# Two head groups of projections moved ahead of the slot loop, with another order of the opening transfers

**Trace summary.** One profiled execution on the slowest core, in us unless ns is written; L12 is line 12 of the kernel. 1 busy time (PEld: TensorE's weight loads), 2 busy tenths in 40 slices (PEclk: granted clock), 3 DMA queues, 4 the chain that ended last, 5 costly groups with the idle time before them and its releaser, 6 DMA issues.

```text
span 1749.2 us, 30895 instructions
## 1 busy us (share of the span) xinstructions
PE 1672.3 (96%) x10626; PEld 1110.4 (63%) x10626; DVE 1264.9 (72%) x2785; ACT 974.2 (56%) x1939; POOL 1162.6 (66%) x964
## 2 busy tenths in 40 slices
PE   5999999999999889999998999999999999999998
PEld 4766666667666557877853556565565656656566
DVE  5677777777777657768876777868777686777745
ACT  4555565556655443434355666666566666666554
POOL 2556556566564555645466887878798787878774
PEclk9999999999999889999998999999999999999999
DMA  6556565565655464666535534525444353533210
GB/s 199 151 152 170 146 165 168 150 173 145 166 156 134 123 222 136 206 199 198 177 99 145 148 97 117 133 62 154 107 112 108 97 138 84 155 95 100 62 43 31
DMA packets 167272, 237.29 MB, mean 136 GB/s; under 512 B 22086, under 2 KB 73286, under 8 KB 167116
## 3 DMA queue, kind: packets, MB, share of 16 engines
q1 hardware_dynamic: 167116, 235.31, 48.5%
HBM read 91.57 MB, written 41.94 MB: 76 GB/s over the span
## 4 chain that ended last, share of the span: by engine, by line
PE 74%; POOL 9%; DMA 4%; issue 4%; DVE 4%; ACT 4%; SPq 1%; POOLq 0%; ACTq 0%; DVEq 0%
PE bank L1652 9%; PE bank L201 7%; POOL cross_added L1974 7%; PE bank L202 6%; PE bank L203 6%; PE bank L1522 5%; PE bank L305 5%; PE bank L1490 5%; PE bank L1461 5%; PE bank L356 4%; PE bank L369 4%; PE bank L1558 2%; PE bank L327 2%; PE bank L1536 1%; PE bank L900 1%
## 5 line engine op out<-in xcount | busy, mean ns | idle before, releaser
L1471 DVE TENSOR_REDUCE cross_negmax<-bank 128x1 f32<-128x512 f32 x512 | 338.9, 675 | 147.7 <-PE bank L1461 145.2
L1738 ACT ACTIVATE cpt<-bank 128x512 f32<-128x512 f32 x512 | 297.7, 596 | 143.2 <-PE bank L1490 139.2
L430 ACT ACTIVATE pt<-bank 128x256 f32<-128x256 f32 (+3 forms) x512 | 217.7, 445 | 243.1 <-PE bank L305 238.9
L548 DVE CUSTOM_DVE_ANT_0 bank<-bank,future 128x128 f32<-128x128 f32 (+3 forms) x512 | 244.6, 493 | 124.5 <-PE bank L356 120.5
L1974 POOL TENSOR_TENSOR cross_added<-cross_added,cpt 128x2048 f32<-128x2048 f32 x61 | 280.0, 4590 | 11.4 <-ACT cpt L1738 11.0
L1490 PE MATMUL bank<-cqk 98*128 98x512 f32 x512 | 225.6, 441 | 8.6 <-ACT cpt L1738 8.3
L618 POOL TENSOR_SCALAR_AFFINE_SELECT pt<-pt 128x512 f32<-128x512 f32 x128 | 81.1, 634 | 229.9 <-ACT pt L430 229.8
L1461 PE MATMUL bank<-cqk 96*128 96x512 f32 x512 | 211.5, 417 | 11.5 <-DVE cross_negmax L1471 8.9
L1974 POOL TENSOR_TENSOR cross_added<-cpt,cpt 128x2048 f32<-128x2048 f32 x32 | 146.7, 4583 | 82.7 <-ACT cpt L1738 82.7
L305 PE MATMUL bank<-qk 98*128 98x256 f32 (+2 forms) x512 | 180.3, 358 | 9.3 <-ACT pt L430 4.1
L356 PE MATMUL bank<-qk 96*128 96x256 f32 (+2 forms) x512 | 169.9, 336 | 4.5 <-DMA qk<-stage 4.5
(11 more groups left out here) (207 smaller groups left out, 3623.7 us busy)
## 6 DMA issues: line engine op xcount, KB each, us to landing
qk<-stage SPq DMA_DIRECT2D x384, 128.0 KB, 2.4
cqk<-cstage SPq DMA_DIRECT2D x384, 128.0 KB, 2.3
scratch_memory<-memory SPq DMA_DIRECT2D x32, 512.0 KB, 3.8
ma<-scratch_memory SPq DMA_DIRECT2D x32, 512.0 KB, 3.9
raw<-in_x_t SPq DMA_DIRECT2D x32, 256.0 KB, 3.0
v<-in_x SPq DMA_DIRECT2D x32, 256.0 KB, 3.3
scratch_y_ar<-y_ar SPq DMA_DIRECT2D x32, 256.0 KB, 2.4
my_ar<-scratch_y_ar SPq DMA_DIRECT2D x32, 256.0 KB, 4.5
```

The costliest lines, as they stand in the source:

```text
L548: dve.tensor_tensor_reduce(out=scores, in0=scores, in1=sh.future[:, SEQ - P * (qt + 1):SEQ], scale=-1.0, scalar=-NEG, op0=ALU.add, op1=ALU ...
L1471: dve.reduce_max(s.negmax[gm % 2][:, col:col + 1], max_bank(sh, m)[:, :], AX, negate=True).then_inc(s.dve_max, 1)
L1738: act.activation(s.pt[step % 3][:, j, :], sh.bank[2 + n % 2][:, :], ACT.Exp, scale=SCALE_CROSS).then_inc(s.act_exp, 1)
```

**Old kernel.**

- time, median of 3: 1753.45 us (1751.81 to 1754.72)
- profiled execution, its own time: 1750.89 us
- its span: 1749.2 us
- PE busy: 1672.3 us (96%)
- DVE, POOL, ACT busy: 1264.9 (72%), 1162.6 (66%), 974.2 us (56%)
- chain that ended last: PE 74%, POOL 9%, DMA 4%, issue 4%, DVE 4%, ACT 4%

**Task.**

```python
def attn(x, w_attn, b_attn, w_k2, b_k2, w_proj, b_proj):       # x is 8 x 512 x 512, 16 heads of 32
    q, k = split(x @ w_attn.T + b_attn); v = x                 # cut into heads
    p = softmax(where(causal, q @ k.T * scale, -inf))
    y_ar = p @ v
    e  = v[1:] - y_ar[:-1]
    qa = -leaky_relu(-q[1:] * scale, 0.02)
    ka = sigmoid((x[:-1] @ w_k2.T + b_k2) * scale * 0.02)
    y_ma = tril(qa @ ka.T) @ e
    return (y_ar + [0, y_ma]) @ w_proj.T + 2 * b_proj
x = layernorm(x + attn(x, ...))
x = layernorm(x + cross_attention(ctx, ctx, x, ...))
x = layernorm(x + experts(x, ...))                             # top 2 of 8, SiLU
```

**Change tried.** Each x chunk and its query weight chunk are issued one behind the other and count on one semaphore. The biases get a semaphore of their own, and the K2 weights no longer wait for the query weights to be split. TensorE projects all of group 0 (12 chunks) and Q of group 1 ahead of the loop, which now starts at slot -24; K of group 1 stands in slots -24 to -21. ScalarE and VectorE do the evictions that belong to these ahead of the loop too. The sync engine sends the first two heads of stack 0, the memory operands of group 0, then the other two heads, then stack 1.

```diff
-SELF_SLOTS = range(-3 * SLOTS, NS + SLOTS)
+SELF_SLOTS = range(-SELF_LEAD, NS + SLOTS)
+SECOND_KEYS = {-SELF_LEAD + c: GROUPS + c for c in range(GROUPS)}
+SECOND_HIGH, SECOND_LOW = -SELF_LEAD + GROUPS, -SELF_LEAD + GROUPS + 1
 def self_tensor(pe, s, second, third, cw, sh):
+    for i in range(3 * GROUPS):
+        self_project(pe, s, sh, 0, i)
+    for i in range(GROUPS):
+        self_project(pe, s, sh, 1, i)
...
             on, i = PROJECTED[kt, j]
-            if 0 <= g + on < NG:
+            if 1 <= g + on < NG and (g + on > 1 or i >= 2 * GROUPS):
                 self_project(pe, s, sh, g + on, i)
+        if n in SECOND_KEYS:
+            self_project(pe, s, sh, 1, SECOND_KEYS[n])
 def self_scalar(act, s, second, third, cw, sh):
     for c in range(GROUPS):
-        act.wait_ge(s.raw_landed[c], 16)
+        act.wait_ge(s.raw_landed[c], 32)
         act.activation(s.xt_hi[0][:, c, :], s.raw[c][:, :], ACT.Copy).then_inc(s.act_xt, 1)
-    for i in range(2 * GROUPS):
+        self_weight_high(act, s, c)
+    for i in range(GROUPS, 2 * GROUPS):
         self_weight_high(act, s, i)
     act.wait_ge(s.dve_bias, 2)
+    self_query_high(act, s, sh, 0)
+    self_weight_high(act, s, 2 * GROUPS)
+    self_weight_high(act, s, 2 * GROUPS + 1)
+    self_key_high(act, s, sh, 0)
+    self_weight_high(act, s, 2 * GROUPS + 2)
+    self_weight_high(act, s, 2 * GROUPS + 3)
+    self_second_tanh(act, s, sh, 0)
+    self_second_one(act, s, 0)
+    self_query_high(act, s, sh, 1)
+    self_x_high(act, s, GROUPS)
     for n in SELF_SLOTS:
...
+        if n == SECOND_HIGH:
+            self_key_high(act, s, sh, 1)
 def self_vector(dve, s, second, third, cw, sh):
...
-    for i in range(GROUPS):
-        self_weight_low(dve, s, i)
-    dve.wait_ge(s.act_w, GROUPS + 1)
+        self_weight_low(dve, s, c)
+    dve.wait_ge(s.bias_landed, 16 * 2)
...
     dve.wait_ge(s.dve_bias, 2)
+    self_query_low(dve, s, sh, 0)
+    self_query_memory(dve, s, sh, 0)
+    self_weight_low(dve, s, 2 * GROUPS)
+    self_weight_low(dve, s, 2 * GROUPS + 1)
+    self_key_low(dve, s, sh, 0)
+    self_weight_low(dve, s, 2 * GROUPS + 2)
+    self_weight_low(dve, s, 2 * GROUPS + 3)
+    self_query_low(dve, s, sh, 1)
     for n in SELF_SLOTS:
...
+        if n == SECOND_LOW:
+            self_key_low(dve, s, sh, 1)
+            self_query_memory(dve, s, sh, 1)
 def self_sync(sp, s, second, third, cw, sh):
     for c in range(GROUPS):
         sp.dma_start(s.raw[c][:, :], t["x_t"][0, tile_of(c), :]).then_inc(s.raw_landed[c], 16)
-    for i in range(3 * GROUPS):
-        which, c = WEIGHTS[i // GROUPS], i % GROUPS
...
-        if i == 2 * GROUPS:
-            sp.wait_ge(s.act_w, GROUPS)
-        sp.dma_start(s.pt[i // GROUPS][:, c, :], src).then_inc(s.w_landed[i // GROUPS % 2], 16)
...
+        self_load_weight(sp, s, c)
+    sp.dma_start(s.bias[:, 0:2 * GROUPS], t["b_attn"]).then_inc(s.bias_landed, 16)
+    sp.dma_start(s.bias[:, 2 * GROUPS:], t["b_k2"]).then_inc(s.bias_landed, 16)
+    for i in range(GROUPS, 3 * GROUPS):
+        self_load_weight(sp, s, i)
+    for x in (GROUPS, GROUPS + 1):
+        self_load_x(sp, s, x)
     for g in range(2):
         self_load_v(sp, s, g)
+    self_stack(sp, s, 0, range(0, 2))
+    self_store_memory(sp, s, 0)
+    self_stack(sp, s, 0, range(2, PER))
+    self_stack(sp, s, 1, range(PER))
+def self_load_weight(sp, s, i):
...
+    landed = s.raw_landed[c] if which == Q else s.w_landed[i // GROUPS - 1]
+    sp.dma_start(s.pt[i // GROUPS][:, c, :], src).then_inc(landed, 16)
+def self_stack(sp, s, d, heads):
+    sp.wait_ge(s.dve_k, d + 1)
+    sp.wait_ge(s.dve_q, 2 * d + 1)
+    if d >= 3:
+        sp.wait_ge(s.pe_st, SLOTS * (d - 2))
+    load_stack(sp, s.kq[d % 3], s.stage[d % 2], s.kq_landed[d % 3], heads)
```

More of the change, by code:

```diff
@@ L234, in __init__ @@
         self.raw_landed = [sem(f"raw_landed{c}") for c in range(GROUPS)]
-        self.w_landed = [sem(f"w_landed{i}") for i in range(2)]
+        self.w_landed = [sem(f"w_landed{i}") for i in (K, K2)]
+        self.bias_landed = sem("bias_landed")
         self.kq_landed = [[sem(f"qk_landed{r}_{j}") for j in range(PER)] for r in range(3)]
@@ L262 @@
 WEIGHTS = (Q, K, K2)
-LANDED = (16 * GROUPS, 16 * (GROUPS + 2), 16 * 2 * GROUPS)
 NORM = TILES + 1
-SELF_SLOTS = range(-3 * SLOTS, NS + SLOTS)
+SELF_SLOTS = range(-SELF_LEAD, NS + SLOTS)
+SECOND_KEYS = {-SELF_LEAD + c: GROUPS + c for c in range(GROUPS)}
+SECOND_HIGH, SECOND_LOW = -SELF_LEAD + GROUPS, -SELF_LEAD + GROUPS + 1
 ROUND_AT = {NS - 2: -1, NS: 0, NS + 7: 1, NS + 12: 2}
@@ L431, in self_scalar @@
                            scale=SCALE_SELF).then_inc(s.act_exp, 1)
[L432 to L443, removed]
+        if n == SECOND_HIGH:
+            self_key_high(act, s, sh, 1)
+        if kt == 0 and j == 1 and 2 <= g + 2 < NG:
+            self_key_high(act, s, sh, g + 2)
+        if kt == 1 and j == 2 and 1 <= g + 2 < NG:
+            self_second_tanh(act, s, sh, g + 2)
         if kt == 1 and j == 0 and 0 <= g - 1 < NG:
@@ L448, in self_scalar @@
             act.activation(s.y_raw[:, :], sh.bank[4][:, :], ACT.Copy).then_inc(s.act_raw, 1)
[L449 to L453, removed]
+        if kt == 2 and j == 0 and 1 <= g + 2 < NG:
+            self_second_one(act, s, g + 2)
         if kt == 2 and j == 1 and 0 <= g < NG:
@@ L465, in self_scalar @@
                            ACT.Copy).then_inc(s.act_sh, 1)
[L466 to L477, removed]
+        if kt == 3 and j == 1 and 2 <= g + 3 < NG:
+            self_query_high(act, s, sh, g + 3)
         if kt == 3 and j == 3 and GROUPS < g + 7 < NG:
@@ L480, in self_scalar, with self_query_high, self_key_high, self_second_tanh @@
     arrive(act, sh.self_done)
+def self_query_high(act, s, sh, d):
+    if d >= 2:
+        for j in range(PER):
+            act.wait_ge(s.kq_landed[(d - 2) % 3][j], 48 * ((d - 2) // 3 + 1))
+    act.wait_ge(s.pe_q, d + 1)
+    act.activation(s.stage[d % 2][:, 0, :].bitcast(F32R), sh.bank[7][:, :], ACT.Identity,
+                   bias=bias_column(s, Q, d)).then_inc(s.act_q, 1)
+    if d >= 1:
+        act.wait_ge(s.dve_q, 2 * d)
+    act.activation(s.relu[:, :], sh.bank[7][:, :], ACT.Relu, bias=s.bias_relu[:, d % GROUPS:d % GROUPS + 1],
+                   scale=-RELU).then_inc(s.act_q, 1)
+def self_key_high(act, s, sh, d):
+    act.wait_ge(s.pe_k, d + 1)
+    act.activation(s.stage[d % 2][:, 2, :].bitcast(F32R), sh.bank[6][:, :], ACT.Identity,
+                   bias=bias_column(s, K, d)).then_inc(s.act_k, 1)
+def self_second_tanh(act, s, sh, d):
+    act.wait_ge(s.pe_k2, d + 1)
+    if d >= 1:
+        act.wait_ge(s.memory_stored, 16 * d)
+    act.activation(s.memory[:, 1, 1:SEQ], sh.bank[7][:, 0:SEQ - 1], ACT.Tanh, bias=bias_column(s, K2, d),
+                   scale=KSCALE).then_inc(s.act_k2, 1)
+def self_second_one(act, s, d):
+    ka = s.memory[:, 1, 1:SEQ]
+    act.wait_ge(s.act_k2, 2 * d + 1)
+    act.activation(ka, ka, ACT.Copy, bias=1.0).then_inc(s.act_k2, 1)
 def self_x_high(act, s, x):
     b, c = divmod(x, GROUPS)
-    act.wait_ge(s.raw_landed[c], 16 * (b + 1))
+    act.wait_ge(s.raw_landed[c], 16 * (b + 2))
     if b >= 2:
@@ L498, in self_weight_high @@
     c, cols, raw = self_weight(s, i)
-    act.wait_ge(s.w_landed[i // GROUPS % 2], LANDED[i // GROUPS])
+    if i < GROUPS:
+        act.wait_ge(s.raw_landed[c], 32)
+    else:
+        act.wait_ge(s.w_landed[i // GROUPS - 1], 16 * GROUPS)
     act.activation(s.w_hi[:, c, cols], raw, ACT.Copy).then_inc(s.act_w, 1)
@@ L532, in self_vector @@
     dve.wait_ge(s.dve_bias, 2)
+    self_query_low(dve, s, sh, 0)
[6 more added lines that the diff above has]
+    self_query_low(dve, s, sh, 1)
     for n in SELF_SLOTS:
         g, kt, j = split_slot(n)
-        if g == -2 and kt == 0 and j == 3:
-            for i in range(2 * GROUPS, 3 * GROUPS):
-                self_weight_low(dve, s, i)
         if n in ROUND_AT:
@@ L550, in self_vector @@
                                      accum_out=s.negmax[gm % 2][:, col:col + 1]).then_inc(s.dve_max, 1)
[L551 to L556, removed]
+        if n == SECOND_LOW:
+            self_key_low(dve, s, sh, 1)
+            self_query_memory(dve, s, sh, 1)
+        if kt == 0 and j == 2 and 2 <= g + 2 < NG:
+            self_key_low(dve, s, sh, g + 2)
         if 0 <= g - 1 < NG and not LATE_NORM <= g < NG - 1:
@@ L566, in self_vector, with self_query_low, self_query_memory, self_key_low @@
             self_norm(dve, s, sh, g - 1, PER * kt + j - 11)
[L567 to L576, removed]
-    arrive(dve, sh.self_done)
+        if kt == 3 and j == 2 and 2 <= g + 3 < NG:
+            self_query_low(dve, s, sh, g + 3)
+            self_query_memory(dve, s, sh, g + 3)
+    arrive(dve, sh.self_done)
+def self_query_low(dve, s, sh, d):
+    st = s.stage[d % 2]
+    dve.wait_ge(s.act_q, 2 * d + 2)
+    dve.scalar_tensor_tensor(out=st[:, 1, :].bitcast(F32R), in0=sh.bank[7][:, :], scalar=bias_column(s, Q, d),
```

(55 more changed lines are left out.)

**Predicted.** The prediction took TensorE to bound the kernel, with slot 0's begin deciding the time. Terms 2.8 + 3.7 + 2.4 - 1.5 = 7.4 us put slot 0 near 43 us and the time at 1746.2 us, range 1742.5 to 1750.5.

**Effect.** The kernel needs nearly the same time, 0.31% less.

| | before | changed |
|---|---|---|
| time, median of 7 | 1753.45 us (1749.85 to 1759.45) | 1748.29 us (1746.40 to 1749.97) |
| ratio | | 0.9969 (95%: 0.9958 to 0.9980) |
| span of the profiled execution | 1749.2 us | 1745.0 us |
| PE busy | 1672.3 us (96%) | 1673.3 us (96%) |
| first score; slot 0 | 25.45; 50.42 us | 24.72; 43.52 us |

What follows compares the result with a forecast made beforehand.

Steps and rivals of the forecast that it cites:

- TensorE bounds, and what counts is slot 0: Whole kernel: TensorE busy in 96% of the span, hardly idle once exponentials run, so slot 0's begin, 50.42 us before, counts.
- Pairing the loads lets TensorE start at 5 to 6 us, but the last chunks still set the end: Opening: last weight chunks set the end of group 0's projections; K2 ends near 22 us, first score close to 25.45 us.
- the way to the other side: Opening: serial ScalarE and VectorE hold K2 and Q of group 1 until about 29 us; 1751 us; within 0.2%: chance 0.16.
- the sum: Start to slot 0: 2.8 + 3.7 + 2.4 - 1.5 = 7.4 us gained, slot 0 near 43 us.
- Q of group 1, done ahead of the first score, gives 2.8 us: Behind the first score: Q's 12 matmuls at 0.24 us are already done there, 2.8 us gained.
- K of group 1 ends some ten slots earlier, and stack 1 leaves near 30 us: Before slot -8: K ends ten slots earlier relative to its readers; stack 1 issued near 30 us, from 35.84 us before.
- The wait of 3.7 us goes and 2.4 us of clock come back, less 1.5 us for VectorE's maxima: Before slot 0: stack 1 wait and the 0.50 clock behind it go; maxima pace slots -20 to -17, 1.5 us lost.
- Slot 0's gain arrives undiminished: From slot 0 to the kernel's end: what moves slot 0, 7.4 us by the sum, should arrive undiminished.

Runs made afterwards that it cites:

- stack 0 whole: Against the changed kernel, all four heads of stack 0 sent ahead of the memory operands of group 0, as before; 1749.74 us in one execution.

**Why the gain came, and where the prediction was off.**

The kernel took 1748.29 us where 1746.2 us (1742.5 to 1750.5) was predicted; before it took 1753.45 us.

**The main cause.** TensorE starts the exponentials (slot 0) at 43.52 us, 50.42 before. Of these 6.9 us, 2.0 come up to the eviction of K of group 0 on VectorE (18.00 us for 20.00), and 4.9 behind it (25.5 us from there to slot 0, 30.4 before). The larger part is there because the stack of Q and K of the second group, stack 1, is sent at 30.05 us, 35.84 before, so that TensorE no longer waits 3.7 us for it, nor runs at the lower clock behind that wait. With K of group 1 alone put back to its late slots TensorE waited 3.2 us for that stack again, slot 0 stood 29.6 us behind the eviction instead of 25.5 and 26.0 in the two traces of the change, and the kernel took 1752.11 us, its ratio to the one before 1.0004 (0.9990 to 1.0018).

That does not make the early K the whole gain. The new order of the loads alone took 1748.36 us, a ratio of 0.9982 (0.9971 to 0.9992), and this interval overlaps that of the whole change. What the moved work adds to the loads is shown by the traces (slot 0 at 46.75 us with the loads alone, 43.52 and 44.48 with the change), and not by the times. Nor is an early stack 1 enough by itself. In all seven traces with an edit slot 0 stood 13.4 to 13.9 us behind the issue of that stack, but only where it left late, with K put back and with the loads alone, did TensorE wait for it by more than 3 us; where it left early, other waits took its place.

**TensorE bounds, and what counts is slot 0.** Right: TensorE is busy 1672.3 us before and 1673.3 us after, 96% both times.

**Pairing the loads lets TensorE start at 5 to 6 us, but the last chunks still set the end.** It started at 6.9 us instead of 11.3; K of group 0 was multiplied 2.8 us sooner (the last matmul ends at 16.44 us for 19.25), and only 2.0 us reached its eviction (18.00 us for 20.00). The last 0.8 us went to an order of the change itself: VectorE split two K2 weight chunks, from 16.80 us on and for 1.28 us, ahead of that eviction, whose other operand ScalarE had ready at 17.17 us. The first score came at 24.72 us, close to the 25.45 of before, as predicted, and the way to the other side, Q of group 1 held back to about 29 us at the lower clock, did not come: it ended at 24.9 us, at a granted clock of 1.00. The loads nevertheless have a value of their own, which the sum did not name: alone they brought slot 0 to 46.75 us and the ratio to 0.9982 (0.9971 to 0.9992); with the old loads and all else as changed the ratio was 0.9990 (0.9979 to 1.0001), with slot 0 at 45.89 us. By slot 0, neither half gives the whole.

**Q of group 1, done ahead of the first score, gives 2.8 us.** This term was mis-sized. With Q of group 1 back in the slots, and K four slots later for it, the way from the K eviction of group 0 to slot 0 took 27.0 us instead of 25.5 and 26.0: 1.2 us. The 2.8 us counted all of Q's matmuls; but Q ahead of the first score also holds that score back: it came 6.7 us behind the K eviction with the change and 4.7 us with Q in the slots, and a wait of 1.6 us for stack 0 was part of those 4.7. The sum as a whole stayed near the measurement (7.4 us forecast, 6.9 measured) partly by luck: it took the first score as unmoved, which with Q ahead of it was the work of the loads. Their 2.0 us and the 1.2 us of Q together stand for the 2.8 us, and the prediction did not keep them apart.

**K of group 1 ends some ten slots earlier, and stack 1 leaves near 30 us.** The issue came at 30.05 us, but not by ten slots. The last chunk of that K stood in slot -16 before and stands in slot -21 now, five slots earlier; its eviction began at 35.07 us before and at 29.27 us with the change.

**The wait of 3.7 us goes and 2.4 us of clock come back, less 1.5 us for VectorE's maxima.** The signs of all three came out. The wait is gone, the granted clock over 40 to 45 us is 1.00 for 0.50, and TensorE waited 1.35 us for the maxima. Together that is 4.6 us forecast; putting K of group 1 back cost 3.8 us, so this part was sized 0.8 us too high. In a second trace the 1.4 us wait for the maxima was followed by a stretch at a clock of 0.76, and slot 0 was 1 us later. The Trainium skill, "TensorE: Matmul & The Clock Gate", section "Wait — 56ns, not 53.3ns?", puts matmuls of 512 columns 426.7 ns apart at the lower level and 215.7 ns at the higher; the trace of the changed kernel agrees on the first (two such matmuls start at 813.92 and 814.34 us, 0.42 us apart), and has 0.23 to 0.24 us on the second, so for these operands the measured distance holds.

**What was not seen: the next gate.** The two transfers with the row shifts of group 0, which slot 0 needs, come from the same sync engine as the twelve transfers of stack 1, which occupy it for 8.65 us. TensorE did not wait for them before. With the change it waited 0.9 us in the first trace and not in the second, and with Q in the slots 2.9 us.

With Q in the slots 2.0 us of it are the issuing queue: the shifts were ready at 40.65 us and issued at 42.66 us. In the first trace of the change the queue cost almost nothing (ready at 39.78 us, issued at 39.91); there the transfers themselves were slow. These rows give the median time from issue to landing, before (47 to 49 us) and changed (39.5 to 41.5 us):

```profile
qk<-self_shift SPq DMA_DIRECT2D x2, 8.0 KB, 1.8
qk<-self_shift SPq DMA_DIRECT2D x2, 8.0 KB, 3.1
```

In the changed trace they follow the 512 KB store of the memory operands (`scratch_memory`) by 0.5 us, from issue to issue, and a load of 256 KB by 1.2 us. In the four traces where that is so they took 3.0 to 3.2 us; in the one where the store went 1.2 us ahead 2.4 us, and in the three where it went 1.8 us or more ahead 1.8 to 2.0 us. The shifts of the next group follow a store by 0.7 us in all eight traces and took 2.4 to 2.5 us. So large transfers right ahead go with a slow landing; no kernel here had them moved, and the cause is not shown.

The Trainium skill, "DMA: Bandwidth & Descriptors", section "Anatomy of one DMA — SWDGE (gpsimd) path", says that a semaphore wait of a DMA happens on the issuing sequencer before dispatch. The traces here agree: with K of group 1 late, the queue issued nothing from the end of stack 0 at 27.95 us to 34.69 us, right behind the eviction of that K (33.92 us, 0.74 us long), and the x chunk that stands behind stack 1 left at 43.29 us.

**Slot 0's gain arrives undiminished.** For the change this is not refuted: the gain was 6.9 us in one trace and 5.9 us in the other, and the time gained 5.4 us (3.5 to 7.4 by the interval). For three other kernels the upper end of the time's interval lies under the gain of slot 0 in their trace: 1.8 us for 2.3 with K late, 3.7 for 4.5 with the old loads, 3.5 for 4.1 with Q in the slots. Along the trace the lead goes from 6.8 to 5.6 us between 150 and 205 us, where two waits for row shifts appear (0.43 and 0.60 us), and falls by up to 3.3 us in the memory phase, where TensorE stood still at 812 us. All seven traces with an edit lost 0.6 to 1.9 us of their lead between slot 0 and 590 us, and five of them have a wait of 0.5 to 0.8 us for row shifts near 190 us that the trace of before has not. That stand-still was absent in the second trace and came again (2.25 us, with no releaser shown) in the one with stack 0 whole, so it is not a cost of each execution; and six of the seven traces with an edit lost 0.2 to 4.6 us of their lead between slot 0 and the end, measured against the single trace of before, whose execution took 1750.89 us, less than the median of its kernel. Whether some of that is a cost of the earlier start, or only luck of that one trace, stays open. With it stays open why the time came 2 us above the forecast 1746.2 us, while slot 0 came 0.5 us behind the forecast 43 us in one trace and 1.5 us in the other.

**What to carry to other kernels.**

In an opening, look for the transfer that the first wait behind the fill names, and ask when its last operand is evicted: moving that one projection ahead was worth 3.8 us at slot 0, while starting the engine 4.4 us earlier brought the K eviction only 2.0 us forward. Price work that is moved ahead by what it lets leave sooner, not by its matmuls. Write down what stands behind it and ahead of the next small transfer in the issuing queue, for that can be the next wait (0.9 us here, 2.9 us with Q in the slots). Differences of a few microseconds in one trace are safe to compare near the place of the edit, and not hundreds of microseconds later.

**What the runs showed of the hardware.**

- The changed kernel's opening varied between two executions: K of group 0 was evicted at 18.00 and 18.52 us, and slot 0 began at 43.52 and 44.48 us. Over the six traces of five kernels with the new loads that eviction began from 18.00 to 19.62 us.
- A wait of 1.35 us of TensorE was followed by full clock in one execution of the changed kernel, and by a clock of 0.76 over 30 to 35 us in another. So the same wait did not cost the same twice.
- Twelve transfers of 128 KB issued back to back took the sync engine 7.7 to 9.0 us, 0.65 to 0.75 us each.
- Two transfers of 8 KB landed 1.8 us behind their issue where no large transfer had been issued in the 1.9 us ahead of them (before, and the loads alone), and 3.0 to 3.2 us behind it where a load of 256 KB and a store of 512 KB had been issued 1.2 and 0.5 us ahead (four traces). In the first trace of the change the DMA engines were busy 89.1% of 39.5 to 41.5 us, and before 20.3% of 47 to 49 us.
